# Five expert mixtures of a transformer kernel: weights loaded in the stage before, the router's product turned round, and VectorE's multiply by up in place of GpSimd's

## The chip, the cores and the metric

The kernel runs on one core of one Trainium2 chip. The metric is the device time of one execution, in microseconds (us), as the median of several runs. The engines are PE (TensorE, with PEld for its weight loads), DVE (VectorE), ACT (ScalarE), POOL (GpSimd) and SP (SyncE, which here only issues DMAs).

## What is computed

Four transformer layers on `x` of shape (2, 512, 128), fp32, each `x + attention(conditioning(x))` and then `x + ffn(conditioning(x))`, with a different kind of block every time. Five of these blocks are mixtures of 8 experts over all 1024 tokens. Four have the form below (`L1_cond`, `L2_cond`, `L2_cond2`, `L3_cond`; here called grouped), with M = 64 and one shared expert of width 128; `g` is one 64-vector per batch:

```python
logits_h = x @ wt.T
logits_g = jnp.repeat(g @ wg.T, s, axis=0)
logits = (logits_h + logits_g / GE_TEMP) / (1.0 + 1.0 / GE_TEMP)
scores = jax.nn.softmax(logits, axis=-1)
topk_w, topk_idx = jax.lax.top_k(scores, K)            # K = 2, then normed
gp = _leaky(jnp.einsum('th,ehm->etm', x, w_gate))      # max(v, 0.01 v)
up = jnp.einsum('th,ehm->etm', x, w_up)
y_all = jnp.einsum('etm,emh->eth', gp * up, w_down)
y = (selected y_all * topk_w).sum(1)
p = _leaky(x @ sw_gate) * (x @ sw_up) @ sw_down
y = y + p
```

The fifth (`L0_ffn`; here called rerouted) has 8 experts of width 128, silu in place of the leaky function, no `g` and no shared expert, and a small 8x8 similarity matrix that can move an expert's tokens to a similar one.

## The kernel before

The program is a list of stages written out by hand in `program`. A stage is a `Stage` with a `Block`: each engine runs its own list of instructions and then meets the others at a barrier, the Block's end; SP takes part in it, so a stage ends no sooner than SP has issued its DMAs. After the barrier POOL clears the stage's semaphores, one instruction each, before its own part of the next stage. The order on each engine is the order in which the code is written; there is no scheduler.

The names in the trace are those of the stages: l0b (attention), l0f (the rerouted mixture), l0s (`add_columns`), l0t (`rows_to_columns`), l1c (a grouped mixture), l1a, l1b (attentions), l1f (`phase_ffn`), l1t, l2c (grouped), l2a (`windowed_attention`), l2t, l2b (grouped), l2f_r (`route`), l2f_x, l2s, l2u, l3c (grouped), l3s and so on.

All five mixtures are the function `mixture`. Tokens lie along the free dimension (`x_cols`, 128 features by 1024 tokens, two halves h of N = 512). A step k is a chunk of 128 hidden units with one half: its gate and its up product are one matmul each, of 128x512 (L1604, L1605; an fp32 matmul is two in the trace's count, x2). A grouped mixture has K = 10 steps (two of the shared expert, eight of the experts), the rerouted one has 16. What the engines do in a grouped mixture:

- SP issues 11 loads at the stage's start (L1530 to L1548): router, group weights, `cond`, shared, gate and up in halves, down.
- PE runs 8 bf16 matmuls of `keep_busy` (L130), waits for the small loads and for DVE's spreading of `cond` (L1684), and then computes the logits as 16 fp32 matmuls of 8 columns: 8 with tokens stationary and the router moving (L1581), 8 for the group's part (L1583). Then come the steps. Ahead of step 8 (`TURN`) the routing weights are transposed (L1555). Then `spread` (L1565, routing weight to each hidden unit) and `out` (L1572, the down product).
- ACT writes 0.01 gate (L1632) and copies up out of PSUM into `us` (L1638) in each step.
- DVE runs the routing (L1687 to L1715: softmax, two maxima, norm) and between its parts `leak(k)`, the maximum of gate and 0.01 gate (L1676); later it scales by the routing weight (L1745).
- POOL multiplies each step by up: `hid * us` (L1666).

PSUM has three pairs of banks for gate and up, so PE starts step k only when step k-3 is out of PSUM:

```python
if k >= 3:
    pe.wait_ge(g_in, k - 2)      # the maximum of step k-3 is done
    pe.wait_ge(u_in, k - 2)      # up of step k-3 is copied (ACT)
```

## Time and profile before

| | us |
|---|---|
| runs of the kernel | 2384.43, 2387.2, 2387.54 (median 2387.2) |
| the profiled execution | 2376.99 |
| its span in the trace | 2375.2 |
| PE busy | 2014.5 (85%) |
| DVE busy | 1263.8 (53%) |
| ACT busy | 983.5 (41%) |
| POOL busy | 311.9 (13%) |
| mean granted PE clock | 0.914 |

The trace covers the profiled execution, which ran 10.2 us under the median of the three timed runs; 1.8 us of it lie outside the span. A busy PE is not a PE at its peak, since a matmul's record covers more than its turn. The granted clock is a share of 2.4 GHz: 1.00 is 2.4 GHz and 0.50 is 1.2 GHz.

### The profile page before, as it was taken

How to read it: one execution, taken by the hardware profiler on the slowest of the kernel's cores; microseconds unless marked ns; L12 is line 12 of the kernel's file. 1: busy time of each engine (PE TensorE's matmuls, PEld its weight loads, DVE VectorE, ACT ScalarE, POOL GpSimd, SP SyncE). 2: the span in 40 equal slices, each digit the busy share in tenths (PEclk: the TensorE clock that was granted, in tenths of full speed). 3: DMA queues.
4: the chain of work that ended last, by engine and by line, in shares of the span. 5: the costliest groups of instructions: out<-in, count | busy, mean ns of one | idle time of the engine just before them, and what ended most of it. 6: DMA issues, size and time to landing. Idle time of an engine off the chain costs nothing. (4 is left out here: it accounts for less than half of the span.)

```text
span 2375.2 us, 34963 instructions
## 1 busy us (share of the span) xinstructions
PE 2014.5 (85%) x11383; PEld 1128.8 (48%) x11448; DVE 1263.8 (53%) x3458; ACT 983.5 (41%) x2469; POOL 311.9 (13%) x484
## 2 busy tenths in 40 slices
PE   3799889969989866998598779988887887899698
...
DMA packets 87440, 85.31 MB, mean 36 GB/s; under 512 B 23702, under 2 KB 65082, under 8 KB 87290
## 3 DMA queue, kind: packets, MB, share of 16 engines
...
q8 instruction: 78, 1.28, 0.2%
...
## 5 line engine op out<-in xcount | busy, mean ns | idle before, releaser
L117 ACT ACT_TABLE_LOAD x40 | 51.3, 1283 | 242.4 <-PEq L90 242.3
L773 ACT ACTIVATE l1b_at_S<-l1b_at_S,l1b_at_nmax 128x513 f32<-128x513 f32 (+3 forms) x128 | 71.1, 556 | 58.1 <-DVE l1b_at_nmax L817 45.6
L773 ACT ACTIVATE l0b_at_S<-l0b_at_S,l0b_at_nmax 128x513 f32<-128x513 f32 (+3 forms) x128 | 71.2, 556 | 57.1 <-DVE l0b_at_nmax L817 45.9
L773 ACT ACTIVATE l0c_at_S<-l0c_at_S,l0c_at_nmax 128x513 f32<-128x513 f32 (+3 forms) x128 | 71.1, 556 | 45.7 <-DVE l0c_at_nmax L817 45.7
L773 ACT ACTIVATE l3b_at_S<-l3b_at_S,l3b_at_nmax 128x513 f32<-128x513 f32 (+3 forms) x128 | 71.2, 556 | 45.6 <-DVE l3b_at_nmax L817 45.5
L817 DVE CUSTOM_DVE_ANT_0 l1b_at_S<-l1b_at_psS,l1b_at_bias,l1b_nnull 128x512 f32<-128x512 f32 (+3 forms) x128 | 65.1, 547 | 46.5 <-PE l1b_at_psS L707 37.1
L817 DVE CUSTOM_DVE_ANT_0 l0b_at_S<-l0b_at_psS,l0b_at_bias,l0b_nnull 128x512 f32<-128x512 f32 (+3 forms) x128 | 65.1, 547 | 45.6 <-PE l0b_at_psS L707 37.2
L773 ACT ACTIVATE l0a_at_S<-l0a_at_S,l0a_at_nmax 128x512 f32<-128x512 f32 (+3 forms) x128 | 71.0, 555 | 44.0 <-DVE l0a_at_nmax L817 44.0
L2185 DVE TENSOR_TENSOR l2f_x_hid<-l2f_x_a,l2f_x_cb 128x512 f32<-128x512 f32 x64 | 44.3, 693 | 77.7 <-ACT l2f_x_a L2166 76.4
L2185 DVE TENSOR_TENSOR l3f_x_hid<-l3f_x_a,l3f_x_cb 128x512 f32<-128x512 f32 x64 | 44.3, 692 | 76.9 <-ACT l3f_x_a L2166 75.8
L817 DVE CUSTOM_DVE_ANT_0 l0c_at_S<-l0c_at_psS,l0c_T,l0c_nnull 128x512 f32<-128x512 f32 (+3 forms) x128 | 65.1, 547 | 36.8 <-PE l0c_at_psS L707 36.8
L817 DVE CUSTOM_DVE_ANT_0 l3b_at_S<-l3b_at_psS,l3b_T,l3b_nnull 128x512 f32<-128x512 f32 (+3 forms) x128 | 65.0, 546 | 36.7 <-PE l3b_at_psS L707 36.7
L817 DVE CUSTOM_DVE_ANT_0 l0a_at_S<-l0a_at_psS,l0a_T 128x512 f32<-128x512 f32 (+3 forms) x128 | 57.4, 486 | 41.4 <-PE l0a_at_psS L707 41.2
L2166 ACT ACTIVATE l2f_x_a<-l2f_x_psH,l2f_x_b 128x512 f32<-128x512 f32 x64 | 44.0, 687 | 76.8 <-PE l2f_x_psH L2138 76.8
L2166 ACT ACTIVATE l3f_x_a<-l3f_x_psH,l3f_x_b 128x512 f32<-128x512 f32 x64 | 44.0, 687 | 74.8 <-PE l3f_x_psH L2138 74.8
L2737 ACT ACTIVATE l3a_mix_Pm<-l3a_mix_ps,l3a_mix_nmax 128x256 f32<-128x256 f32 (+1 forms) x128 | 55.9, 444 | 42.6 <-DVE l3a_mix_nmax L2825 42.6
L2138 PE MATMUL l2f_x_psH<-Z,l2f_x_w 128*128 128x512 f32 x128 | 66.0, 609 | 4.2 <-DMA l2f_x_cb<-expert_weights 4.2
L2138 PE MATMUL l3f_x_psH<-cols,l3f_x_w 128*128 128x512 f32 x128 | 65.6, 605 | 4.2 <-DMA l3f_x_cb<-expert_weights 4.2
L2783 POOL TENSOR_TENSOR l3a_mix_Pm<-l3a_mix_Pm,l3a_mix_rinv 128x512 f32<-128x512 f32 (+1 forms) x64 | 59.1, 930 | 68.6 <-DVE l3a_mix_rinv L2832 68.2
L2825 DVE TENSOR_REDUCE l3a_mix_nmax<-l3a_mix_ps 128x2 f32<-128x512 f32 (+1 forms) x64 | 39.3, 613 | 49.0 <-PE l3a_mix_ps L2616 48.4
L2128 PE MATMUL l3f_x_psY<-l3f_x_hid,l3f_x_w 128*128 128x512 f32 x128 | 64.6, 596 | 0.0
L2128 PE MATMUL l2f_x_psY<-l2f_x_hid,l2f_x_w 128*128 128x512 f32 x128 | 64.6, 596 | 0.0
...
## 6 DMA issues: line engine op xcount, KB each, us to landing
...
```

Source lines behind the costliest of these rows:

```text
L117: act.activation(st.sb(f"table_{func.name}{n}", [P, 1])[:, :], x, func, scale=0.0)
L773: act.activation(x, x, ACT.Exp, bias=nmax[:, s % 2, qt, h:h + 1], scale=-1.0, accum_out=rsum[:, s % 2, qt, h:h + 1]).then_inc(probs, 1)
L817: dve.tensor_tensor_reduce(out=S[:, s % 2, qt, h, 1:1 + n], in0=psS[:, i % 2 * 2 + h, 0:n], in1=add, scale=-1.0, scalar=nnull[:, b * TPB + ...
L2128: pe.matmul(psY[:, h, :], w2s[:, s, f, :], hid[:, j % 4, :], start=False, stop=False, skip_group_check=True).then_inc(y_out, 1)
L2138: pe.matmul(psH[:, j % 4, :], w1s[:, s, f * P:(f + 1) * P], x_cols[:, h * N:(h + 1) * N], start=True, stop=True).then_inc(h_out, 1)
L2166: act.activation(a[:, j % 4, :], psH[:, j % 4, :], func, bias=b1s[:, s, f:f + 1]).then_inc(a_out, 1)
L2185: dve.tensor_tensor(hid[:, j % 4, :], a[:, j % 4, :], cb[:, s, h * N:(h + 1) * N], ALU.mult)\
L2737: act.activation(Pm[:, i % 4, h, lo:2 * P], ps[:, pair * 2 + h, lo:2 * P], ACT.Exp, bias=nmax[:, i % 4, h:h + 1], accum_out=rsum[:, i % 4, ...
L2783: pool.tensor_tensor(x, x, rinv[:, i % 4, :].unsqueeze(2).to_broadcast([P, 2, 2 * P - lo]), ALU.mult)\
L2825: dve.tensor_reduce(nmax[:, i % 4, :], ps[:, pair * 2:pair * 2 + 2, first(t) * P:2 * P], AX.X, ALU.max, negate=True).then_inc(maxed, 1)
```

## The change

- **Loads.** The weights of all mixtures get tiles that live as long as the program (`ExpertLoads`). Each mixture's loads are issued by SP in an earlier stage, at the end of its SP list: l0f's in the attention of l0b, l1c's in l0s, l2c's in the first part of l1f, l2b's in the first part of l2a, l3c's in l2f_r. Gate and up are loaded whole, so a grouped mixture has 9 loads in place of 11. There are ten more semaphores that live to the end of the program, and three fewer in each mixture.
- **Router.** The router's weights (128x8) are stationary and the tokens moving: two matmuls of 8x512, evacuated by DVE and ACT into `lt` (where the group's part, one 8x2 matmul, is added as a per-row scalar), and eight transposes that bring the logits back to 128x64. The fillers of `keep_busy` are gone. Step 0 stands between the router's matmuls and the transposes, step 1 behind them.
- **Multiply by up, in the grouped mixtures.** DVE multiplies by up straight out of PSUM behind its maximum. ACT's copy of up and POOL's multiply are gone; `u_in` now says that DVE has multiplied.
- **Place of the transposes of the routing weights.** `TURN` goes from 8 to 10 in the grouped mixtures (behind the last step) and to 9 in the rerouted one.

```diff
-def add_columns(nc, name, cols, rows, ident, add=True):
+def add_columns(nc, name, cols, rows, ident, add=True, early=None):
...
+        if early is not None:
+            @block.sync
+            def _(sp):
+                early(sp)
...
+class ExpertLoads:
...
+    def grouped(self, sp, n, I, pre):
+        first, rest = self.first_in[n], self.rest_in[n]
+        units = E * DH
+        sp.dma_start(self.router[:, :], I[pre + "wt"]).then_inc(first, 16)
+        sp.dma_start(self.group[:, :], I[pre + "wg"]).then_inc(first, 16)
+        sp.dma_start(self.gcol[:, :], I["cond_64_T"]).then_inc(first, 16)
+        sp.dma_start(self.shared[:, 0, :], I[pre + "sw_gate"]).then_inc(first, 16)
+        sp.dma_start(self.shared[:, 1, :], I[pre + "sw_up"]).then_inc(first, 16)
+        sp.dma_start(self.gate[:, 0:units], I[pre + "w_gate"]).then_inc(rest, 16)
+        sp.dma_start(self.up[:, 0:units], I[pre + "w_up"]).then_inc(rest, 16)
+        sp.dma_start(self.shared[:, 2, :], I[pre + "sw_down"]).then_inc(rest, 16)
+        sp.dma_start(self.down[:, 0:units // P, :], I[pre + "w_down"].rearrange("(c p) n -> p c n", p=P))\
+            .then_inc(rest, 16)
...
-    TURN = 8
+    TURN = K if leaky else 9
...
-            keep_busy(pe, ps[:, 0, :], C, 8)
-            pe.wait_ge(loaded, n_loads)
-            if group:
-                pe.wait_ge(gb_ready, 1)
-            for t in range(NT):
-                last = pe.matmul(L[:, t, :], x_cols[:, t * P:(t + 1) * P], ws[:, :], start=True, stop=not group)
-                if group:
-                    last = pe.matmul(L[:, t, :], gb[:, t // TPB, :], wc[:, :], start=False, stop=True)
-            last.then_inc(logits, 1)
...
+            pe.wait_ge(W.first_in[name], W.first[name])
+            if group:
+                pe.matmul(ps[0:E, 5, 0:B], W.group[:, :], W.gcol[:, :], start=True, stop=True).then_inc(g_ready, 1)
+            for h in range(B):
+                pe.matmul(ps[0:E, 6 + h, :], W.router[:, :], x_cols[:, h * N:(h + 1) * N], start=True, stop=True)\
+                    .then_inc(lt_out, 1)
+            products(0)
+            pe.wait_ge(lt_in, 2)
+            for t in range(NT):
+                last = pe.transpose(L[:, t, :], lt[:, t * P:(t + 1) * P], C.ident[0:E, 0:E])
+            last.then_inc(logits, 1)
+            products(1)
+            pe.wait_ge(W.rest_in[name], W.rest[name])
+            for k in range(2, K):
...
-                act.wait_ge(u_out, k + 1)
-                if k >= 3:
-                    act.wait_ge(p_in, k - 2)
-                act.activation(us[:, k % 3, :], ps[:, 2 * (k % 3) + 1, :], ACT.Copy).then_inc(u_in, 1)
+                if not leaky:
+                    act.wait_ge(u_out, k + 1)
...
-            for k in range(K):
+            for k in range(K if not leaky else 0):
                 pool.wait_ge(g_in, k + 1)
                 pool.wait_ge(u_in, k + 1)
                 pool.tensor_tensor(hid[:, k, :], hid[:, k, :], us[:, k % 3, :], ALU.mult).then_inc(p_in, 1)
...
                     dve.wait_ge(small, k + 1)
                     dve.tensor_tensor(hid[:, k, :], ps[:, 2 * (k % 3), :], hid[:, k, :], ALU.max).then_inc(g_in, 1)
+                    dve.wait_ge(g_in, k + 1)
+                    dve.wait_ge(u_out, k + 1)
+                    dve.tensor_tensor(hid[:, k, :], hid[:, k, :], ps[:, 2 * (k % 3) + 1, :], ALU.mult)\
+                        .then_inc(u_in, 1)
...
-            leak(*range(4, TURN))
+            leak(*range(4, K))
...
-        add_columns(nc, "l0s", Z, X, C.ident)
+        add_columns(nc, "l0s", Z, X, C.ident, early=lambda sp: W.grouped(sp, "l1c", I, "L1_cond_"))
```

PE's order in stage l1c before, from the stage's fillers to its first product; the pair L1581, L1583 stands eight times.

```order
L130 MATMUL l1c_ps<-filler,identb 128x512 x8
L1581 MATMUL l1c_ps<-l1c_ws,cols 128x8
L1583 MATMUL l1c_ps<-l1c_wc,l1c_gb 128x8
...
L1604 MATMUL l1c_ps<-cols,l1c_sw 128x512
L1605 MATMUL l1c_ps<-cols,l1c_sw 128x512
```

The same place with the change (L1604 and L1605 are the gate and the up product here too, `experts_` are the tiles that live on).

```order
L1609 MATMUL l1c_ps<-experts_gcol,experts_group 8x2
L1611 MATMUL l1c_ps<-cols,experts_router 8x512 x2
L1604 MATMUL l1c_ps<-cols,experts_shared 128x512
L1605 MATMUL l1c_ps<-cols,experts_shared 128x512
L1616 MATMUL l1c_ps<-ident,l1c_lt 128x8 x8
```

Sixteen matmuls of 8 columns have become one of 2, two of 512 and eight transposes, and step 0 has moved ahead of the logits.

DVE's order in l1c before, from the last routing operation to the scaling by the routing weights (L1676 is the maximum, L1739 the evacuation of the turned routing weights).

```order
L1710 RECIPROCAL l1c_den<-l1c_den 128x8
L1715 TENSOR_TENSOR l1c_r<-l1c_r,l1c_den 128x32x8
L1676 TENSOR_TENSOR l1c_hid<-l1c_ps,l1c_hid 128x512 x4
L1739 COPY l1c_cT<-l1c_ps 128x512
L1676 TENSOR_TENSOR l1c_hid<-l1c_ps,l1c_hid 128x512 x2
L1745 TENSOR_TENSOR l1c_hid<-l1c_hid,l1c_ps 128x512 x8
```

The same place with the change (L1708 is the maximum, L1711 the multiply by up; the pair stands six times here).

```order
L1750 RECIPROCAL l1c_den<-l1c_den 128x8
L1755 TENSOR_TENSOR l1c_r<-l1c_r,l1c_den 128x32x8
L1708 TENSOR_TENSOR l1c_hid<-l1c_ps,l1c_hid 128x512
L1711 TENSOR_TENSOR l1c_hid<-l1c_hid,l1c_ps 128x512
...
L1779 COPY l1c_cT<-l1c_ps 128x512
L1784 TENSOR_TENSOR l1c_hid<-l1c_hid,l1c_ps 128x512 x8
```

DVE has 20 operations of 128x512 for the ten steps where it had 10, and the evacuation stands behind all of them.

SP's list in stage l0s, which was empty before, with the change.

```order
L1501 DMA experts_router<-in_L_cond_wt 128x8
L1502 DMA experts_group<-in_L_cond_wg 64x8
L1503 DMA experts_gcol<-in_cond_T 64x2
L1504 DMA experts_shared<-in_L_cond_sw_gate 128x128
L1505 DMA experts_shared<-in_L_cond_sw_up 128x128
L1506 DMA experts_gate<-in_L_cond_w_gate 128x512
L1507 DMA experts_up<-in_L_cond_w_up 128x512
L1508 DMA experts_shared<-in_L_cond_sw_down 128x128
L1509 DMA experts_down<-in_L_cond_w_down 128x4x128
```

These nine have moved two stages ahead, from the head of l1c, where eleven stood.

## Rows read from the trace of the kernel before

**Rows 1.** Windows, one row per mixture stage (l0f to l3c); columns in line one.

```profile
core 0: us, PE busy (x) PEld busy (x) DVE busy (x) ACT busy (x) POOL busy (x), PEclk, DMA share, GB/s
711.17:768.39 57.22, 54.89 (x176) 25.01 (x176) 25.50 (x59) 22.99 (x39) 21.95 (x23) 0.96 0.09 28
772.93:820.45 47.52, 42.59 (x123) 22.07 (x124) 21.23 (x45) 14.88 (x25) 16.59 (x16) 0.86 0.08 22
1177.58:1223.67 46.09, 41.14 (x123) 20.93 (x124) 21.50 (x45) 14.88 (x25) 16.60 (x16) 0.89 0.08 22
1358.87:1405.20 46.33, 43.04 (x123) 22.09 (x124) 21.49 (x45) 13.59 (x24) 16.59 (x16) 0.83 0.08 22
1543.96:1591.01 47.05, 44.28 (x123) 22.64 (x124) 20.05 (x45) 13.59 (x24) 16.57 (x16) 0.81 0.08 22
```

**Rows 2.** Timeline, head of l1c: start, length, engine, operation, [idle before].

```profile
772.93 0.35 SPq L1530 DMA_DIRECT2D l1c_ws<-in_L_cond_wt  x1
...
774.25 0.58 SPq L1533 DMA_DIRECT2D l1c_gcol<-in_cond_T  x1
...
777.01 0.57 PE L1581 MATMUL l1c_ps<-l1c_ws,cols 128*128 128x8 f32 x2 [2.15 <-DVE l1c_gb L1684]
...
785.36 2.07 PE L1604 MATMUL l1c_ps<-cols,l1c_sw 128*128 128x512 f32 x2
785.47 0.22 DVE L1687 COPY l1c_s<-l1c_ps 128x64 f32<-128x64 f32 x1 [8.60 <-PE l1c_ps L1583]
...
791.49 1.02 PE L1604 MATMUL l1c_ps<-cols,l1c_gate 128*128 128x512 f32 x2
```

**Rows 3.** Windows around stages l0f, l1c, l2c, l3c (PEclk: granted clock).

```profile
711.00:714.60 3.60, 3.38 (x9) 1.13 (x9) 0.00 (x0) 1.49 (x2) 1.75 (x7) 0.50 0.50 151
773.00:775.00 2.00, 1.67 (x7) 0.65 (x8) 0.00 (x0) 1.42 (x2) 1.99 (x3) 1.00 0.05 6
...
777.00:785.30 8.30, 8.29 (x32) 7.93 (x32) 0.00 (x0) 0.00 (x0) 0.67 (x1) 0.50 0.39 107
...
788.80:790.60 1.80, 1.80 (x3) 0.67 (x2) 0.56 (x3) 0.60 (x1) 0.67 (x1) 0.50 0.00 0
...
1177.80:1179.60 1.80, 1.67 (x7) 0.58 (x6) 0.00 (x0) 1.28 (x2) 1.80 (x3) 1.00 0.06 3
1559.50:1562.00 2.50, 2.50 (x4) 1.00 (x3) 0.45 (x2) 1.16 (x2) 1.26 (x1) 0.50 0.00 0
```

**Rows 4.** Timeline, VectorE and GpSimd in the middle of stage l1c.

```profile
792.43 1.27 POOL L1666 TENSOR_TENSOR l1c_hid<-l1c_hid,l1c_us 128x512 f32<-128x512 f32 x1 [1.24 <-ACT l1c_us L1638]
...
792.57 1.21 DVE L1699 SCALAR_TENSOR_TENSOR l1c_r<-l1c_oh,l1c_s 128x64 f32<-128x64 f32 x1
...
799.28 0.43 DVE L1715 TENSOR_TENSOR l1c_r<-l1c_r,l1c_den 128x256 f32<-128x256 f32 x1
...
799.63 1.88 DVE L1676 TENSOR_TENSOR l1c_hid<-l1c_ps,l1c_hid 128x512 f32<-128x512 f32 x3
```

**Rows 5.** Timeline, the tail of stage l1c.

```profile
809.45 1.14 PE L1565 MATMUL l1c_ps<-l1c_cT,l1c_sel 32*128 32x512 f32 x8
...
819.85 0.60 ACT L1643 ACTIVATE Z<-l1c_ps 128x512 f32<-128x512 f32 x1 [12.53 <-PE l1c_ps L1572]
```

**Rows 6.** Timeline, stages l0s and l0t, and the last weight load of l1c.

```profile
768.65 0.86 PEld L275 LDWEIGHTS l0s_turned<-ident,Z 128*128 128x128 f32 x8 [1.73 <-issue]
...
770.95 0.86 PEld L250 LDWEIGHTS l0t_turned<-ident,X 128*128 128x128 f32 x8 [1.44 <-issue]
...
778.36 0.43 SPq L1548 DMA_DIRECT2D l1c_down<-in_L_cond_w_down  x1
```

**Rows 7.** Timeline, stage l0f: its first product and its first routing copy.

```profile
716.79 1.10 PE L1604 MATMUL l0f_ps<-cols,l0f_gate 128*128 128x512 f32 x2
716.97 0.23 DVE L1687 COPY l0f_s<-l0f_ps 128x64 f32<-128x64 f32 x1 [6.80 <-PE l0f_ps L1581]
```

**Rows 8.** Timeline, the first GpSimd instruction of the stage behind l1c.

```profile
822.75 0.12 POOL L1797 MEMSET l1a_own<- 128x32 f32 x1 [14.03 <-issue]
```

More of the change, by code:

```diff
@@ L583, in head_groups, with attend @@
     return ((0, 1),) if qt < 2 else ((0,), (1,))
[L586 removed]
+def attend(nc, name, qT, kT, v, C, span, mask=None, nnull=None, pnull=None, toeplitz=None, side=None, loads=None, copies=(), ahead=(),
+           early=None):
     per = P // span
@@ L645, in _ @@
                                 .then_inc(bias_in[pair % 2 * 2 + h], 16)
+            if early is not None:
+                early(sp)
             st.wait_ahead(sp, ahead)
@@ L1348, in _ @@
                 sp.dma_start(sim[:, 0, :], similarity).then_inc(loaded, 16)
+            if early is not None:
+                early(sp)
             st.load_ahead(sp, ahead)
@@ L1481, in mixture @@
+def mixture(nc, name, x_cols, W, dst, C, norm, temper=1.0, group=False, shared=False, similarity=False):
+    leaky = shared
     chunk = DH if leaky else P
@@ L1605, in _ @@
                 pe.matmul(ps[:, 2 * (k % 3) + 1, :], u, x, start=True, stop=True).then_inc(u_out, 1)
-            pe.wait_ge(d_in, 32 if leaky else 16)
-            pe.wait_ge(g_in, K)
-            pe.wait_ge(u_in, K)
+            pe.wait_ge(W.first_in[name], W.first[name])
[12 more added lines that the diff above has]
+            for k in range(2, K):
+                if similarity and k == 6:
+                    pe.wait_ge(mask_ready, 1)
+                    for t in range(NT):
+                        last = pe.matmul(cnt[:, 0, :], C.ones[:, :], oh1[:, t, :], start=t == 0, stop=t == NT - 1)
+                    last.then_inc(counted, 1)
+                if k == TURN:
+                    turn()
+                products(k)
+            if TURN == K:
+                turn()
+            pe.wait_ge(g_in, K - 1)
+            pe.wait_ge(u_in, K - 1)
             for k in range(first):
-                pe.wait_ge(p_in, k + 1)
+                pe.wait_ge(u_in if leaky else p_in, k + 1)
                 out(k)
@@ L3065, in program @@
         loads = BiasLoads(nc, life, ("l0c", "l0a", "l3b"))
+        W = ExpertLoads(nc, ctx, life, ("l0f", "l1c", "l2c", "l2b", "l3c"))
         bias_tables(nc, "tables", I, I["x"], X, (("L0_cond_", loads.table["l0c"]), ("L3_cond2_", loads.table["l3b"])),
```

169 lines of the change are left out of this document (80 added, 89 removed).

## The prediction

> **What bounds the kernel now.** I read the windows of the five mixture stages first, then the timeline of one grouped stage, l1c, from head to tail, and last the stages that are to host the moved loads. The five stages take 57.2, 47.5, 46.1, 46.3 and 47.1 us [rows 1], 244 of the span's 2375; nothing else is touched, so this is what the change can reach. Each grouped stage has a head, a middle and a tail.
>
> The head lasts 12.5 us. The stage starts at 772.93; the last small load, `gcol`, is issued at 774.25, DVE spreads it, and PE's first router matmul starts at 777.01. Sixteen fp32 matmuls of 8 columns then last until 785.36, when step 0 starts; DVE takes the logits at 785.47 [rows 2]. The granted clock was 1.00 for the fillers (773 to 775) and 0.50 from 777 until 790.6, that is, 1.2 GHz through the whole head and the first two steps [rows 3]: step 0 and 1 together took 6.1 us (785.36 to 791.49) [rows 2].
>
> In the middle DVE alternates between routing and maxima. A routing operation of 128x64 takes 0.22 us [rows 2] except when POOL multiplies: the one at 792.57 took 1.21 us and ended at 793.78, with POOL's at 793.70 [rows 4]. There are three such in a grouped stage. The routing weights are done at 799.71 [rows 4], and `spread` can start at 809.45; from there to the end of ACT's last copy, 820.45, it is 11.0 us [rows 5]. That tail isn't changed.
>
> **The change part by part.** I give every time as a distance from the stage's start.
>
> *Head.* PE has no load to wait for and starts after 0.25 us. The group's matmul costs at most 0.5. A router matmul has 512 moving columns, two passes like a gate matmul: a step (gate and up) at low clock is 3.4 us (four passes of 512 columns at 1.2 GHz are 1.71; in fp32 a matmul is two instructions of 512, and a pair of those takes about 0.86 at 2.4 GHz and 1.71 at 1.2, which gives the 6.1 us of the two steps above with the clock rising on the way). So both router matmuls cost 3.4 at 1.2 GHz and 1.7 at 2.4. This 8-row product isn't in the trace; I take the 128-row product's time as it stands, since the columns are the same, and see nothing below it. Then step 0 (1.7 or 3.4), in whose shadow DVE and ACT evacuate the logits (0.6 to 0.7 each, the time of 128x512 in rows 4 and 5), and eight transposes at about 0.13 (eight took 0.9 us of weight loads in l0s [rows 6]), 1.0 or 2.0.
>
> Which clock holds? Dense work at 1.2 GHz began at 711.2 in l0f and the clock was up at 714.6; in l1c it began at 785.4 and was up at 790.6 [rows 3]: 3.4 to 5.2 us, I take 4.4. l1c, l2b and l3c will start low: l2b and l3c have the lowest mean clock today, 0.83 and 0.81 [rows 1], and ahead of l1c PE has more than five near-idle microseconds (l1c's fillers were still at 1.00 five microseconds behind l0f, but it fell to 0.50 by 777). The rise then falls into step 0: start 0.25, group 0.5, router to 4.2, step 0 to 6.4, transposes to 7.4, logits at DVE at 7.6. In l2c the fillers ran at 1.00 [rows 3] and dense work will follow at once, so I take the high clock throughout: 5.2. Bounds: 5.2 for all if the clock is up everywhere, 9.7 if it rises only 4.4 us behind the router.
>
> The Trainium skill's page "TensorE: Matmul & The Clock Gate" (Part 4, PE-mode transpose) says that transposes do not count as busy time for the clock as matmuls do. By it l2c, with only l1t's transposes ahead of it, could start low too, which would cost 2.4 us; the window at 1177.8 says otherwise, though fillers stood in it.
>
> *Middle.* DVE now carries it. From the logits: 23 small routing operations at 0.25 (0.22 and the handover), 0.3 for ACT's exponential between them and 0.2 more for the 128x256 one, 6.2. Ten pairs of maximum and multiply: the maximum 0.69, its handover 0.04, and then the next instruction starts 0.6 later (three maxima took 1.88 in all [rows 4]), 1.33 a pair, 13.3. The evacuation of the turned weights 0.7. Handovers 0.0 to 0.3. Together 20.2. The multiply reads PSUM and one SBUF tile as the scaling L1745 does; I bound the pair at 1.2 below and 1.45 above, 1.3 us a stage either way. Does PE keep up? Step k waits for the pair of step k-3. Steps 0 to 2 are out by 11 us; step 9 can start when pair 6 is done, 15.4 after the logits, its product and the transposes take 2.8, and DVE's last three pairs take 4.0. So PE is hidden, but only by about a microsecond. ACT has one 0.6 operation a step, and POOL none. The three stalls behind POOL (1.0 each) are gone with its multiply; the sum above already has them at 0.22.
>
> Those stalls are the second place for a page. "SBUF — State Buffer" in the Trainium skill (the section on its two sides) says that a DVE operation with two SBUF inputs and a GpSimd operation that reads SBUF hold one port pair in turn, for the whole instruction. The equal ends in rows 4 agree. Were the stall a mere dependency instead, it would stay, and 3 us in each of four stages would be missing from the gain: 2367.5.
>
> *New lengths.* 7.6 + 20.2 + 11.0 = 38.8 for l1c, l2b and l3c, 36.4 for l2c. Against [rows 1]: 8.7, 7.5, 8.3 and 9.7 saved, 34.2.
>
> *The loads' new places.* In l0b, l1f, l2a and l2f_r SP has finished its own list long before the stage ends, and 4.8 us of issuing more is hidden by that: eleven loads took 5.86 us in l1c (772.93 to 778.79), so nine take 4.8 [rows 2, 6]. If a cover were missing, each would cost up to 4.8. In l0s it is missing. l0s starts at 768.65 and l0t at 770.95 [rows 6], 2.3 us for the whole stage; SP needs until 773.45, and with 0.3 for the barrier l0t starts at 773.75, 2.8 us late. PE, DVE, ACT and POOL all wait for SP there. l1c then starts at 775.7 with its first five loads issued by 771.6: landed.
>
> *The rerouted stage.* l0f's step 0 started 5.6 after the stage (716.79) and its logits were at 5.8 [rows 7]. Now the router at 0.25 runs low until the clock rises at 3.4 [rows 3], ends at 3.65, step 0 at 5.35, transposes at 6.3. The logits are 0.7 later, but one step of 1.7 is already done: PE's stream gains 5.6 + 1.7 - 6.3 = 1.0. PE sets the end there (54.9 of 57.2 busy [rows 1]). Bounds -0.5 and 2.0.
>
> *The end.* Ten semaphores more to clear. Behind l1c, POOL's first operation came 2.3 us after the stage's end [rows 5, 8], with 29 semaphores cleared in it: 0.07 each, 0.7 at the program's very end.
>
> Sum: 34.2 - 2.8 + 1.0 - 0.7 = 31.7 us. Against the profiled execution's own 2376.99 that gives 2345.3; the runs' median is 10.2 above that execution, and I put the saving on the median: 2387.2 - 31.7 = 2355.5.
>
> **The rivals.**
> - *The clock rises late* (8 rows of router weights don't lift it, and l2c starts low): logits at 9.7 in three stages and at 7.6 to 9.7 in l2c, 6.3 + 2.4 to 4.5 us. For it: in l1c the clock stayed at 0.50 all through the 8.3 us of 8-column matmuls [rows 3]; in l3c it was still low at 1562, 18 us into the stage [rows 3]. Against: the new router streams 512 columns a pass. About 2365.
> - *The clock is up early everywhere*: 2.4 less in three stages, 2348.
> - *The gain is handed back to SP*: every host stage, not l0s alone, is held by its nine issues, 4 x 4.8 = 19.2 more: 2374.7. Against it: those stages hold whole routings or parts of an attention of their own, and SP's list there is short.
> - *Slower*: without fillers and with holes between PE's steps, the clock stays at 1.2 GHz through whole grouped stages. Then PE is the bound: 0.8 + 3.4 for the router, ten steps 34, transposes 4, spreads and ten down products 22, about 64 us, 25 above my 38.8. It decides from 31.7 / 25 = 1.3 such stages of the four. Against it: the holes are well under a microsecond each, and the steps' total work stays above four fifths of the time.
> - *Nothing gained*: DVE's pairs cost so much more than 1.33 that the middle eats the head's gain. That would need 2.1 a pair; no DVE operation of this size takes more than 0.69.
>
> **How the numbers follow.** My forecast 0.68, clock late 0.20, early 0.05, handed back 0.02, nothing gained 0.02, slower 0.03. The range goes from the early clock (2348) less the lower price of the pairs, 2343, to the late one (2365) plus their upper price, 2370. Within 0.2% (4.8 us) is what a measurement of this kernel can't tell from no change. Faster 0.95, same 0.02, slower 0.03.
>
> **What the new profile would show.** Stage l1c of 38 to 39 us, its logits at 7 to 8; DVE with no operation of 128x64 above 0.3 us; DVE busy nearly without a gap from the logits to the evacuation; l0s 5.1 us long with the release from SP; l0f about a microsecond shorter. I am wrong if PEclk reads 0.50 beyond 9 us of a grouped stage, if DVE waits for PE in the last steps, or if a host stage other than l0s has grown.

## The result, and the profile after

The changed kernel takes 2356.8 us (median of 4 runs, 2354.6 to 2366.3), the kernel before beside it 2387.0: a ratio of 0.9883, 95% interval 0.9854 to 0.9912. That is 30.2 us less by the medians, where 31.7 were forecast, and 2355.5 as the time. Run again, the changed kernel took 2355.9 beside 2384.3 (ratio 0.9873, 0.9851 to 0.9896), 28.4 us less.

The profiled execution took 2358.74 us, 1.9 above its median. First the page: span, then the busy time of each engine.

```profile
span 2356.9 us, 34719 instructions
PE 1996.5 (85%) x11332; PEld 1091.8 (46%) x11332; DVE 1281.9 (54%) x3499; ACT 962.7 (41%) x2434; POOL 262.1 (11%) x444
```

Then windows of the changed kernel, one a stage: l0f, l0s, l0t, l1c, l1a, l2c, l2b, l3c. They answer to [rows 1], with the small stages and l1a added. The columns are those of [rows 1]; the last but two is the granted clock.

```profile
710.20:768.66 58.46, 55.91 (x164) 22.97 (x164) 27.63 (x60) 23.23 (x40) 22.29 (x22) 0.93 0.00 1
768.66:773.83 5.17, 1.07 (x8) 0.86 (x8) 1.28 (x2) 0.00 (x0) 0.00 (x0) 0.89 0.36 108
773.83:776.70 2.87, 1.94 (x8) 1.57 (x8) 0.69 (x1) 0.60 (x1) 0.00 (x0) 0.50 0.50 153
776.70:815.03 38.33, 34.36 (x98) 13.25 (x98) 24.94 (x55) 9.37 (x16) 4.03 (x6) 0.96 0.00 0
815.03:884.50 69.47, 44.52 (x168) 22.91 (x168) 36.05 (x60) 12.47 (x20) 0.59 (x3) 0.78 0.02 5
1176.30:1212.52 36.22, 33.07 (x98) 13.15 (x99) 24.93 (x55) 9.36 (x16) 4.04 (x6) 1.00 0.00 0
1348.80:1386.93 38.13, 35.01 (x98) 13.42 (x99) 24.95 (x55) 8.06 (x15) 4.04 (x6) 0.95 0.00 1
1526.00:1564.31 38.31, 35.14 (x98) 13.48 (x99) 24.95 (x55) 8.08 (x15) 4.03 (x6) 0.94 0.00 0
```

The grouped stages have 26 matmul instructions fewer each (124 by the code, of which [rows 1] shows 123, to 98: eight fillers and 32 for the short router matmuls are gone, fourteen for the new router came), GpSimd lost its ten multiplies (16.6 to 4.0 us), and VectorE gained them (21.2 to 24.9). l0s has more than doubled, and l1a, which the change does not touch, is 3.5 us longer.

The timeline of l1c, from its first matmul to the spread, in the changed kernel (start, length, engine, line, operation, and in brackets the idle time before and its end); it answers to [rows 2, 4, 5].

```profile
776.74 0.19 PE L1609 MATMUL l1c_ps<-experts_gcol,experts_group 64*8 64x2 f32 x2 [0.93 <-PEq L90]
776.86 3.17 PE L1611 MATMUL l1c_ps<-cols,experts_router 128*8 128x512 f32 x4
...
781.88 0.66 PE L1616 MATMUL l1c_ps<-ident,l1c_lt 8*128 8x8 f32 x8
...
782.57 0.22 DVE L1727 COPY l1c_s<-l1c_ps 128x64 f32<-128x64 f32 x1 [2.98 <-PE l1c_ps L1616]
...
788.06 0.23 DVE L1739 SCALAR_TENSOR_TENSOR l1c_r<-l1c_oh,l1c_s 128x64 f32<-128x64 f32 x1
...
793.16 0.42 DVE L1755 TENSOR_TENSOR l1c_r<-l1c_r,l1c_den 128x256 f32<-128x256 f32 x1
...
793.51 0.68 DVE L1708 TENSOR_TENSOR l1c_hid<-l1c_ps,l1c_hid 128x512 f32<-128x512 f32 x1
...
794.83 0.68 DVE L1708 TENSOR_TENSOR l1c_hid<-l1c_ps,l1c_hid 128x512 f32<-128x512 f32 x1
795.06 1.10 PE L1604 MATMUL l1c_ps<-cols,experts_gate 128*128 128x512 f32 x2 [0.61 <-DVE l1c_hid L1711]
...
800.99 0.69 DVE L1711 TENSOR_TENSOR l1c_hid<-l1c_hid,l1c_ps 128x512 f32<-128x512 f32 x1
801.16 1.88 PE L1593 MATMUL l1c_ps<-l1c_hid,experts_shared 128*128 128x512 f32 x4
802.97 1.14 PE L1586 MATMUL l1c_ps<-l1c_cT,l1c_sel 32*128 32x512 f32 x8
```

Read it in three steps. The logits reach DVE 5.9 us after the stage's start (before: 12.5). The routing operation that took 1.21 us in [rows 4] takes 0.23. A pair of maximum and multiply repeats after 1.32 us (793.51, 794.83), PE waits for DVE at 795.06, and the spread (L1586) starts at 802.97, 20.4 behind the logits (before: 24.0).

Head is the time from a stage's start to the logits at DVE, middle from there to the spread. The lengths of whole stages below run from a stage's first instruction to the next one's (l1a's from its first instruction on a compute engine, DVE's memset; SP's first load is issued 0.2 us before that in the kernel before and 0.5 in the changed one), with a second profile of each kernel (their runs are among the experiments):

| us | before | before, again | after | after, again |
|---|---|---|---|---|
| l0f | 57.5 | 57.4 | 58.5 | 58.6 |
| l0s + l0t | 4.3 | 4.3 | 8.1 | 8.0 |
| l1c | 47.9 | 47.9 | 38.3 | 38.4 |
| l1a | 65.9 | 66.0 | 69.5 | 69.4 |
| l2c | 46.3 | 44.2 | 36.2 | 36.2 |
| l2b | 46.6 | 46.0 | 38.2 | 38.1 |
| l3c | 47.3 | 45.9 | 38.3 | 36.2 |
| l0a | 194.7 | 197.8 | 194.6 | 198.0 |
| l3a | 380.5 | 386.4 | 386.6 | 386.2 |
| l3f | 145.1 | 147.8 | 147.7 | 147.3 |
| span | 2375.2 | 2385.2 | 2356.9 | 2359.7 |

On the means of two, the grouped stages gain 36.1 us; l0f gives back 1.1, l0s and l0t 3.7, l1a 3.5. That leaves 27.8, beside 30.2 and 28.4 by the medians. The mean spans differ by less, 21.9 us: l3a, l2a and l3f are 3.0, 1.1 and 1.1 us longer on these means, and the next section asks whether that is the change's doing.

### The profile page after: what moved, and what is told of

It reads as the page before. It is cut to its first block and busy times, and to the rows that moved or that the text cites. A ratio compares the mean times of both kernels' runs of the same rounds, so it can differ in the third digit from the quotient of the medians.

```text
span 2356.9 us, 34719 instructions
## 1 busy us (share of the span) xinstructions
PE 1996.5 (85%) x11332; PEld 1091.8 (46%) x11332; DVE 1281.9 (54%) x3499; ACT 962.7 (41%) x2434; POOL 262.1 (11%) x444
## 5 line engine op out<-in xcount | busy, mean ns | idle before, releaser
L781 ACT ACTIVATE l0b_at_S<-l0b_at_S,l0b_at_nmax 128x513 f32<-128x513 f32 (+3 forms) x128 | 71.1, 556 | 57.2 <-DVE l0b_at_nmax L825 45.9
L781 ACT ACTIVATE l1b_at_S<-l1b_at_S,l1b_at_nmax 128x513 f32<-128x513 f32 (+3 forms) x128 | 71.1, 557 | 57.1 <-DVE l1b_at_nmax L825 45.9
L825 DVE CUSTOM_DVE_ANT_0 l1b_at_S<-l1b_at_psS,l1b_at_bias,l1b_nnull 128x512 f32<-128x512 f32 (+3 forms) x128 | 65.2, 547 | 45.8 <-PE l1b_at_psS L715 37.4
L825 DVE CUSTOM_DVE_ANT_0 l0c_at_S<-l0c_at_psS,l0c_T,l0c_nnull 128x512 f32<-128x512 f32 (+3 forms) x128 | 65.0, 546 | 36.7 <-PE l0c_at_psS L715 36.7
L825 DVE CUSTOM_DVE_ANT_0 l3b_at_S<-l3b_at_psS,l3b_T,l3b_nnull 128x512 f32<-128x512 f32 (+3 forms) x128 | 65.0, 546 | 36.7 <-PE l3b_at_psS L715 36.7
L825 DVE CUSTOM_DVE_ANT_0 l0a_at_S<-l0a_at_psS,l0a_T 128x512 f32<-128x512 f32 (+3 forms) x128 | 57.4, 486 | 41.4 <-PE l0a_at_psS L715 41.2
L2775 ACT ACTIVATE l3a_mix_Pm<-l3a_mix_ps,l3a_mix_nmax 128x256 f32<-128x256 f32 (+1 forms) x128 | 56.0, 445 | 45.9 <-DVE l3a_mix_nmax L2863 45.9
```

The lines of the kernel that those rows point to most:

```text
L781: act.activation(x, x, ACT.Exp, bias=nmax[:, s % 2, qt, h:h + 1], scale=-1.0, accum_out=rsum[:, s % 2, qt, h:h + 1]).then_inc(probs, 1)
L825: dve.tensor_tensor_reduce(out=S[:, s % 2, qt, h, 1:1 + n], in0=psS[:, i % 2 * 2 + h, 0:n], in1=add, scale=-1.0, scalar=nnull[:, b * TPB + ...
L2775: act.activation(Pm[:, i % 4, h, lo:2 * P], ps[:, pair * 2 + h, lo:2 * P], ACT.Exp, bias=nmax[:, i % 4, h:h + 1], accum_out=rsum[:, i % 4, ...
```

## The experiments

**Both kernels again.** The two first profiles differ by only 18.3 us, 12 less than the medians, and l3a and l3f looked as if the change had made them longer. No edit.

> The changed kernel once more, nothing else. Time: 2356.8 us within 0.3%. The question is the stages that the change does not touch but that grew in its first profile against before: l1a 65.9 to 69.5 us (clock 0.87 to 0.78), l3a 380.5 to 386.6, l3f +2.6, l2a +1.3, l1f +1.0, together some 15 us that take back part of the 37 us won in the grouped stages. Theory 1 (the granted clock of those stages differs from one execution to the next): this profile has other lengths in them, l1a or l3a nearer to before's by over 2 us. Theory 2 (the change moves these stages against the clock's rhythm, always the same way): l1a 69.5 and l3a 386.6 again within 0.5 us.

> The kernel before once more, nothing changed, for a second profile of it. Its first profiled execution was 10 us under its median, and the changed kernel's profiles show l1a, l3a and l3f longer by 3.6, 6 and 2.6 us than it. Theory 1 (those stages differ from one execution to the next, and the first profile of before was a fortunate one): l3a between 381 and 387 and not 380.5 again, l3f 145 to 148. Theory 2 (the change lengthens them): l3a 380.5, l3f 145.1, l1a 65.9 again within 0.5. Both: 2385 us within 0.3%, and the five mixture stages 57.5, 47.9, 46.3, 46.6 and 47.3 within 1.5 each.

The changed kernel: 2355.9 us, 0.9873 of before. Before: 2383.2 us, 0.9994 (0.9978 to 1.0010), with a profiled execution of 2387.05. Windows of before's second profile: l1a, l3a, l3f.

```profile
824.90:890.90 66.00, 41.29 (x168) 21.81 (x168) 36.01 (x60) 12.47 (x20) 0.60 (x3) 0.87 0.02 6
1595.20:1981.60 386.40, 318.29 (x2057) 184.63 (x2058) 163.60 (x519) 152.52 (x409) 117.10 (x119) 0.92 0.04 10
2231.10:2378.90 147.80, 133.78 (x326) 58.09 (x326) 52.26 (x96) 47.82 (x70) 0.00 (x0) 0.91 0.19 58
```

Neither theory of the first expectation holds alone. l3a and l3f are as long here as in the changed kernel, so neither needs the change to be that long, and before's first profiled execution had short ones. That the change adds nothing to them on average is not shown: l3f was near 145 in two of the three profiles of kernels without the early loads, and in one of the eleven with them. l1a is 66.0 again, and 69.4 in the changed kernel again: those 3.5 us are the change's doing.

**The old multiply in the new stage.** In the grouped stages ACT copies up, GpSimd multiplies, and the turn stands before step 8:

```diff
-    TURN = K if leaky else 9
+    TURN = 8 if leaky else 9
@@ scalar
-                if not leaky:
-                    act.wait_ge(u_out, k + 1)
+                act.wait_ge(u_out, k + 1)
...
@@ gpsimd
-            for k in range(K if not leaky else 0):
+            for k in range(K):
@@ vector, leak()
-                    dve.tensor_tensor(hid[:, k, :], hid[:, k, :], ps[:, 2 * (k % 3) + 1, :], ALU.mult)\
-                        .then_inc(u_in, 1)
```

> The changed kernel with the old multiply in the grouped stages: ACT copies the up product out of PSUM, GpSimd multiplies, the turn of the weights stands before step 8 again. Early loads and new router stay. Theory 1 (the multiply's part adds to the rest): from the logits to the spread a grouped stage takes before's 24.0 us instead of 20.4, four times 3.6 = 14 more: 2371. Theory 2 (before's 24.0 held low-clock steps of PE and not only DVE's three stalls; with steps 0 and 1 out early the stalled DVE would have the weights at 11.8 us behind the logits, PE's steps 7, 8, 9 and the turn would follow, spread at 19.4): the part is worth nothing or minus 1.0 a stage: 2353 to 2357. Both expect DVE operations of 128x64 of 1.2 us again.

Measured: 2359.0 us, ratio 0.9890 (0.9867 to 0.9913), beside 0.9873 for the changed kernel measured beside it: no difference that can be told. The stalls are back, four of them in l1c, each beside a GpSimd multiply. Three of them are operations of 128x64, the fourth is one of 128x8 that takes 1.20 us. The first of them in the timeline, GpSimd and DVE:

```profile
786.11 1.27 POOL L1697 TENSOR_TENSOR l1c_hid<-l1c_hid,l1c_us 128x512 f32<-128x512 f32 x1 [5.36 <-DVE l1c_hid L1707]
786.18 1.27 DVE L1304 TENSOR_TENSOR l1c_oh<-l1c_s,l1c_m 128x64 f32<-128x64 f32 x1
```

But the middle is 20.9 us in all four stages, not 24.0 (theory 1) and not 19.4 (theory 2). Given the new head, moving the multiply to DVE is worth 0.5 us a stage, 2 in all. In the routing part four stalls of 1.05 us stand against four multiplies of 0.69, and the routing weights come 1.3 us later here (12.3 behind the logits, 11.0 in the changed kernel). From there to the spread it is 8.6 us here and 9.4 in the changed kernel, where DVE still has six multiplies: that hands 0.8 back. l1c's head, which stands ahead of the multiply, is 7.4 us in this profile, since the clock rose 6.0 us into the stage. And l1a is 65.5 us here, 3.9 less than in the changed kernel.

**The multiply alone**, put into the kernel before (the same lines the other way round).

> The kernel before with only the multiply moved: in the grouped stages DVE multiplies by up out of PSUM behind its maximum, ACT copies nothing, GpSimd multiplies nothing, the turn stands behind the last step. Old loads, old router, fillers. Theory 1 (adds): head 12.5 as before, then 20.4 instead of 24.0, and the first two steps at low clock cost DVE at most 1 of it: 2.6 to 3.6 less in four stages, 2373 to 2377. Theory 2 (PE's low-clock steps set before's 24.0, not DVE): under 1 us a stage, 2383 to 2387.

Measured: 2379.2 us, ratio 0.9968 (0.9950 to 0.9985): 5.1 us less by the medians, 7.6 by the ratio. The middles are 22.7, 22.8, 21.7 and 22.8. So 1.3 to 2.4 us of the 3.1 that the middle gained (23.5, the mean of before's eight, to 20.4) stay away as long as the head is the old one: there PE does steps 0 and 1 after the logits and at the low clock, and DVE waits for them. The expectation had this at 1 at most. l1a is 69.4 in this kernel as well.

**The old router in the new stage**: fillers and sixteen short matmuls, with early loads and DVE's multiply.

```diff
-            for h in range(B):
-                pe.matmul(ps[0:E, 6 + h, :], W.router[:, :], x_cols[:, h * N:(h + 1) * N], start=True, stop=True)\
-                    .then_inc(lt_out, 1)
-            products(0)
...
+            keep_busy(pe, ps[:, 0, :], C, 8)
+            for t in range(NT):
+                last = pe.matmul(L[:, t, :], x_cols[:, t * P:(t + 1) * P], W.router[:, :], start=True, stop=not group)
+                if group:
+                    last = pe.matmul(L[:, t, :], gb[:, t // TPB, :], W.group[:, :], start=False, stop=True)
```

> The changed kernel with the old router in all five mixture stages: eight fillers, then per 128 tokens a matmul with x_cols stationary and 8 columns moving (two in the grouped stages, sixteen in all). Early loads and DVE's multiply stay. Theory 1 (the sixteen short matmuls cost 8.3 us behind fillers of 2 us, as before, since the clock falls there): logits at 10.5 to 10.8 instead of 5.9, 4.6, 6.5, 6.6, that is 19 us in four stages, and 1 to 1.5 a stage more for two steps at low clock: 2376 to 2382. Theory 2 (without the wait for loads between fillers and router the clock stays at 1.00 and they cost half, 4.2): logits at 6.5, 2358 to 2361.

Measured: 2378.5 us, ratio 0.9964 (0.9945 to 0.9982): theory 1's time, 22.5 above the changed kernel, by another split than it said. The heads are 9.5, 8.0, 9.5 and 7.4 (mean 8.6; changed kernel 5.9 in its first profile and 5.4 in the second, before 11.7), the middles 22.0 to 22.8 (mean 22.5). The timeline of PE in l1c's head:

```profile
780.33 3.57 PE L130 MATMUL l1c_ps<-filler,identb 128*128 128x512 bf16 x8 [0.93 <-PEq L90]
783.69 0.43 PE L1613 MATMUL l1c_ps<-experts_router,cols 128*128 128x8 f32 x2
...
787.23 0.40 PE L1615 MATMUL l1c_ps<-experts_group,l1c_gb 64*128 64x8 f32 x2
787.55 0.59 PE L1613 MATMUL l1c_ps<-experts_router,cols 128*128 128x8 f32 x2
...
789.65 2.07 PE L1605 MATMUL l1c_ps<-cols,experts_shared 128*128 128x512 f32 x2
```

The clock is up at 784.1, just behind the router's start. A pair of short matmuls then starts every 0.32 us, and 3.9 us behind that start the pairs slow to 0.52 and step 0 (2.07) runs low. The router's sixteen take 5.9 us instead of 8.3. So the new head is worth 2.7 us a stage up to the logits and 2.0 in the middle (against the first profile), 19 us in all. Step 0 is out before the logits there and the clock stays up. The edit takes three things back at once, the turned product, the missing fillers and the place of step 0, and no run tells them apart. l0f gives back 1.2 of them: it is 57.3 here and 58.5 with the new router.

What the early loads are worth follows from this run and the one before it, which differ in them and in the place of l0f's turn alone: the grouped stages are 181.0 and 169.7 us, 11.3 less, and l0s and l0t 3.8 more, so 7.5. The medians differ by only 0.8, with an interval of some 4 us on each, and other stages of the second profile are longer (l0a by 2.9, l2a by 3.1). The 7.5 us are therefore what the lengths say, and the times do not confirm them.

**l1c's weights in tiles of their own**, so that SP issues them in l0b:

```diff
-        W = ExpertLoads(nc, ctx, life, ("l0f", "l1c", "l2c", "l2b", "l3c"))
+        W = ExpertLoads(nc, ctx, life, ("l0f", "l2c", "l2b", "l3c"))
+        V = ExpertLoads(nc, ctx, life, ("l1c",), "own_")
-                         lambda sp: W.rerouted(sp, "l0f", I, "L0_ffn_"))
+                         lambda sp: (W.rerouted(sp, "l0f", I, "L0_ffn_"), V.grouped(sp, "l1c", I, "L1_cond_")))
-        add_columns(nc, "l0s", Z, X, C.ident, early=lambda sp: W.grouped(sp, "l1c", I, "L1_cond_"))
+        add_columns(nc, "l0s", Z, X, C.ident)
```

> The changed kernel with a second set of weight tiles for l1c alone, so that its nine loads are issued in l0b behind l0f's and no longer in l0s. Theory 1 (SP's issues hold l0s, and the idle PE behind them costs l0t and the head their clock): l0s 5.2 to 2.3 us, l0t 2.9 to 2.0, l1c's head 5.9 to 4.6 as in l2c: 5.1 less than the changed kernel, 2351 (ratio to before 0.985). Theory 2 (only the issues themselves): 2.9 less, 2353, l0t and the head as they are. If the eighteen issues in l0b outlast that stage, l0b grows by up to 5 and the gain is gone: 2356.

Measured: 2351.1 us, ratio 0.9860 (0.9844 to 0.9876). Windows of l0s, l0t and l1c:

```profile
769.50:771.70 2.20, 1.06 (x8) 0.82 (x8) 1.28 (x2) 0.00 (x0) 0.00 (x0) 1.00 0.00 0
771.70:773.70 2.00, 1.06 (x8) 0.86 (x8) 0.69 (x1) 0.60 (x1) 0.00 (x0) 1.00 0.00 0
773.70:810.50 36.80, 33.08 (x98) 13.15 (x98) 24.98 (x56) 9.36 (x16) 4.04 (x6) 1.00 0.00 1
```

Theory 1 holds: l0s takes 2.3, l0t 2.0, l1c's head 4.6, the clock is at 1.00 from l0s to l1c's end, and the three stages are 5.4 us shorter together. l0b is 231.1 (230.6 and 231.3 in the changed kernel): eighteen issues are hidden there. The intervals of this run and of the changed kernel's overlap, as they do in the fillers and the split multiply below, so for these the stages' lengths decide and not the medians.

**Fillers in l0s** (sixteen, behind its transposes, loads left where they are).

```diff
+            if fill is not None:
+                keep_busy(pe, spare[:, :], fill, 16)
```

> The changed kernel with sixteen fillers behind l0s's transposes, in the 4 us in which PE waits for SP's nine issues. Theory 1: the clock stays at 1.00, l0t takes 2.0 instead of 2.9 and l1c's logits come at 4.6 instead of 5.9; l0s stays 5.2: 2.2 less, 2354. Theory 2 (l1c's own router and step 0 lift the clock as soon anyway, and l0t's loss is its own): under 1 us. A rival: the fillers run at 0.50 and take 6.9 us, l0s grows to 8: plus 3.

Measured: 2354.3 us, ratio 0.9862 (0.9844 to 0.9880). l0s takes 5.2, l0t 2.0 and l1c's head 4.6: 2.2 us less by the lengths, as theory 1 has it. The run also separates the two prices of l0s: 2.9 are SP's, 0.9 and 1.3 are the clock that PE loses while it waits for SP.

**Fillers ahead of l1a's load** (ten, on a spare bank).

```diff
+                keep_busy(pe, spare[:, :], C, 10)
                 pe.wait_ge(loaded, 16)
```

> The changed kernel with ten fillers (128x512 bf16 matmuls on a spare bank) ahead of PE's wait for l1a's weights, where PE is idle for 4.4 us. Theory 1 (l1a grew from 65.9 to 69.4 in all profiles of kernels in which this idle time is 3.4 us or more, since its first matmuls then run at a granted clock of 0.50): clock 1.00 in the first 8 us of l1a, l1a 65.9, 3.5 less: 2353. Theory 2 (the clock falls for another reason, further back): l1a 69.4, fillers take 0.43 each instead of 0.21 and delay the first matmul by up to 1.5: 2356 to 2358.

Measured: 2350.4 us, ratio 0.9846 (0.9829 to 0.9864). First two rows of the changed kernel at l1a's start (windows of 2 us), then two of this kernel, the second of them the whole stage from SP's first load on.

```profile
817.00:819.00 2.00, 1.25 (x2) 0.73 (x3) 0.00 (x0) 0.00 (x0) 0.01 (x1) 0.51 0.03 3
819.00:821.00 2.00, 2.00 (x3) 0.77 (x3) 0.00 (x0) 0.60 (x1) 0.00 (x0) 0.50 0.03 3
```

```profile
820.10:822.10 2.00, 2.00 (x6) 0.95 (x5) 0.00 (x0) 1.11 (x2) 0.00 (x0) 1.00 0.03 3
816.09:881.33 65.24, 41.88 (x178) 21.15 (x179) 36.05 (x60) 12.49 (x21) 0.59 (x3) 0.90 0.02 6
```

Theory 1 holds: with the clock at 1.00, l1a takes 64.7 us by the measure of the table (65.2 from SP's first load on) and not 69.4. In the changed kernel it starts at the low clock, behind 4.4 us without a matmul (3.2 in before). What PE waits for is the load of `l1a_w`, first in before, then in the changed kernel:

```profile
823.02 3.27 PE L1811 MATMUL l1a_qkv_ps<-Z,l1a_w 128*128 128x512 f32 x7 [3.21 <-DMA l1a_w<-in_L_attn_w_qkv]
```

```profile
817.75 2.93 PE L1847 MATMUL l1a_qkv_ps<-Z,l1a_w 128*128 128x512 f32 x3 [4.42 <-DMA l1a_w<-in_L_attn_w_qkv]
```

SP issues it 0.54 us behind ACT's last copy (0.25 in before), and the matmul starts 3.25 us behind the issue (2.33 in before). So 0.3 of the 1.2 us more are a later issue and 0.9 a longer way from the issue to PE; why it is longer is not settled. Nor does the idle time alone decide: PE was idle for 3.21, 3.29 and 3.28 us in before, before again and the old multiply, with l1a at 65.5 to 66.0, for 3.41 in the multiply alone, with 69.4, and for 3.23 in the split multiply below, with 67.4. What goes with the length, over all fourteen profiles, is how long the clock was low within l1a's first 10 us: 6.8 us in those at 68.7 to 69.5, 3.4 us in the two at 67.4 and 68.0, and not at all in those at 64.7 to 66.0.

Of the change's parts it is DVE's multiply that l1a's length goes with. In the eight profiles of kernels in which DVE multiplies in every step, and l1a has no fillers, l1a takes 68.0 to 69.5 us, the kernel before with the multiply alone among them. In the three in which GpSimd multiplies in every step it takes 65.5 to 66.0, and in the split multiply 67.4. Why that is so is not settled.

**A multiply that nobody waits for.** GpSimd multiplies two scratch tiles behind each maximum:

```diff
+            if leaky:
+                pool.memset(us[:, :, :], 0.0).then_inc(made, 1)
+                pool.wait_ge(made, QUAD + 2)
+                for k in range(K):
+                    pool.wait_ge(g_in, k + 1)
+                    pool.tensor_tensor(us[:, 2, :], us[:, 0, :], us[:, 1, :], ALU.mult).then_inc(p_in, 1)
+                    pool.wait_ge(p_in, k + 1)
```

> The changed kernel; in the grouped stages GpSimd also multiplies two scratch tiles in SBUF (128x512, zeros) behind each of DVE's ten maxima, and nobody waits for its result. Theory 1 (port: DVE's operations with two SBUF inputs wait while GpSimd reads SBUF): DVE operations of 128x64 of 0.5 to 1.3 us return at three or four places a stage, the middle grows from 20.4 by 1 to 4 us, in all 4 to 14: 2360 to 2370. Theory 2 (the stalls of before were a dependency on GpSimd's product, or on ACT's copy): no 128x64 operation above 0.3, middle 20.4, 2356.

Measured: 2366.0 us, ratio 0.9919 (0.9906 to 0.9933), 9 to 10 above the changed kernel (7.5 of it by the middles). The timelines of the two engines in l1c, GpSimd first:

```profile
788.18 1.27 POOL L1700 TENSOR_TENSOR l1c_us<-l1c_us 128x512 f32<-128x512 f32 x1 [4.32 <-DVE l1c_hid L1715]
790.54 1.27 POOL L1700 TENSOR_TENSOR l1c_us<-l1c_us 128x512 f32<-128x512 f32 x1 [1.09 <-DVE l1c_hid L1715]
```

```profile
788.63 0.91 DVE L1304 TENSOR_TENSOR l1c_oh<-l1c_s,l1c_m 128x64 f32<-128x64 f32 x1
...
790.43 0.69 DVE L1718 TENSOR_TENSOR l1c_hid<-l1c_hid,l1c_ps 128x512 f32<-128x512 f32 x1
...
791.28 0.61 DVE L1310 TENSOR_TENSOR l1c_oh<-desc,l1c_place 128x64 f32<-128x64 f32 x1
```

GpSimd's first ends at 789.45, DVE's routing operation at 789.54; the second at 791.81 and 791.89. DVE's multiply at 790.43, with one input in PSUM, runs beside GpSimd's and keeps its 0.69. The middles are 22.2 to 22.5, 1.8 to 2.1 a stage more. Since nobody waits for these products, the stalls are no dependency: theory 1.

**A multiply split between the engines.** DVE in steps 0 to 3, beside the routing; ACT and GpSimd from step 4 on; turn before step 7.

```diff
-    TURN = K if leaky else 9
+    TURN, SPLIT = (7, 4) if leaky else (9, 0)
@@ scalar
-                if not leaky:
+                if k >= SPLIT:
...
@@ gpsimd
-            for k in range(K if not leaky else 0):
+            for k in range(SPLIT, K):
@@ vector, leak()
+                    if k < SPLIT:
```

> The changed kernel; in the grouped stages DVE multiplies only in steps 0 to 3, beside its routing, and from step 4 on ACT copies the up product and GpSimd multiplies as before the change; the turn stands before step 7. Theory 1 (in the changed kernel DVE is the bound of the middle, six pairs of 1.33 behind the routing weights; the three or four stalls came only from multiplies beside two-SBUF routing operations, which the hybrid doesn't have): routing weights 11.0 behind the logits as now, then the turn 1.0 and three steps of PE 5.2, two down products 1.9: spread at 19.0 to 19.2 instead of 20.4, 5 to 5.6 us less in all: 2351. Theory 2 (PE, not DVE, holds the middle): 20.4 again, 2356. Either way no 128x64 operation above 0.3 us.

Measured: 2349.9 us, ratio 0.9852 (0.9825 to 0.9879). The middle is 19.56 in all four stages, 0.85 less, where 1.2 to 1.4 were expected. So DVE did hold the middle of the changed kernel: there PE's last wait for it ends 12.5 us behind the logits (795.06), here 9.9. From that wait on PE is without a hole up to the spread in both kernels. Its timeline from the turn on:

```profile
794.59 1.04 PE L1576 MATMUL l1c_ps<-ident,l1c_r 128*128 128x128 f32 x8
795.46 1.02 PE L1604 MATMUL l1c_ps<-cols,experts_gate 128*128 128x512 f32 x2
...
800.61 1.88 PE L1593 MATMUL l1c_ps<-l1c_hid,experts_shared 128*128 128x512 f32 x4
802.42 1.14 PE L1586 MATMUL l1c_ps<-l1c_cT,l1c_sel 32*128 32x512 f32 x8
```

That is 0.85 x 4 = 3.4 us; l1a is 2.0 us shorter in this profile, for the reason given above. The rest of the 6 us that the medians differ by is not explained by this and lies within their intervals.

**Fillers ahead of the output projections** of l1a, l1f and l2a (ten each).

```diff
+            keep_busy(pe, spare[:, :], C, 10)
             if n_loads:
                 pe.wait_ge(loaded, n_loads)
```

> The changed kernel with ten fillers ahead of the wait for the weights in the last stage of l1a, l1f and l2a (PE is idle there for 9.0 and 4.7 us in l1a and l2a, and runs its sixteen 128x128 matmuls and all of l2t and l2b's router and step 0 at a granted clock of 0.50). Theory 1 (the fillers lift the clock before the weights land): in l2a 1.9 less, l2t 2.0 instead of 2.9, l2b's logits at 4.6 instead of 6.5, in l1a about 1.5 less: 4.7 to 6 us, 2351. Theory 2 (ten fillers from 0.50 are too few to lift it): l2b's head 6.5, at most 1 us less: 2356.

Measured: 2349.5 us, ratio 0.9857 (0.9831 to 0.9882). Right for l2a: the clock rises behind its ten fillers, l2t takes 2.0 and l2b's head 4.6, 3.9 us less with l2a's own 1.1. Wrong for l1a, 0.4 less only. And l2c lost what it had: its head takes 6.2 instead of 4.6, with its router at 0.50 though l1t had run at full clock. l1f itself is 1.2 us shorter (56.8), since its projection takes 7.8 us instead of 9.9, so l1f and l2c together lose 0.5 and not 1.7. PE's rows, l2a's fillers and l2b's router, then l2c's router:

```profile
1338.78 4.43 PE L130 MATMUL l2a_o_spare<-filler,identb 128*128 128x512 bf16 x10 [0.54 <-PEq L90]
...
1348.53 1.88 PE L1611 MATMUL l2b_ps<-cols,experts_router 128*8 128x512 f32 x4
```

```profile
1174.23 1.07 PE L250 MATMUL l1t_turned<-ident,X 128*128 128x128 f32 x8 [1.03 <-PEq L90]
...
1176.34 3.30 PE L1611 MATMUL l2c_ps<-cols,experts_router 128*8 128x512 f32 x4
```

**All together**: the split multiply, l1c's own tiles, l1a's fillers and those of the output projections.

> The hybrid multiply, l1c's own tiles, the fillers ahead of l1a's load and those in the last stages of l1a, l1f and l2a, all together on the changed kernel. If the parts add (minus 5.3 for the hybrid, 4 to 5 for the tiles, 5 to 6 for l1a's fillers, 4.7 to 6 for the last stages where they lift the clock): 2335 to 2341. If the clock gained in one stage is lost in another and only the parts that take time out of DVE and SP stay: 2346 to 2350.

Measured: 2340.7 us (2337.4 to 2341.7), ratio 0.9810 (0.9784 to 0.9836): faster than both kernels, 44 us under before and 15 to 16 under the change. Windows of l1c, l1a and l2c:

```profile
772.70:808.10 35.40, 32.85 (x99) 13.24 (x100) 20.99 (x49) 12.57 (x22) 11.55 (x12) 1.00 0.00 1
808.10:873.60 65.50, 46.75 (x188) 23.20 (x189) 36.04 (x60) 12.50 (x21) 0.59 (x3) 0.87 0.02 6
1164.60:1201.60 37.00, 34.49 (x98) 13.29 (x98) 20.99 (x49) 12.57 (x22) 11.55 (x12) 0.95 0.00 0
```

It is at the upper end of what was expected: l2b's head takes 4.6 us as well, but l2c's 1.7 us stay lost, and the split is worth 3.4, not 5.3.

## Why the prediction was right, point by point

- **Clock and head.** Forecast 7.6 in three stages and 5.2 in l2c; measured 5.9, 6.5, 6.6 and 4.6. The mechanism held in this profile: three low starts, l2c high. The size was off by 0.6 to 1.7, most in l1c. The group matmul took 0.19 (0.5 assumed), the eight transposes 0.66 (1.0), and in l1c the clock rose 2.8 us into the stage; in l2b and l3c it rose 4.2 and 4.4 us in, as forecast (4.4). Part of it is luck: the same l3c began at full clock in the changed kernel's second profile (4.6) and in three of the eight variants with the new router, and the same l1c had its clock rise later and took 7.4 to 7.5 in three variants. By the page "TensorE: Matmul & The Clock Gate" of the Trainium skill (Part 4) l2c could have started low. Behind l1t's transposes it ran at 1.00 in eight of the ten profiles with the new router, and low only in the two that have fillers ahead of l1f's projection.
- **Middle.** Forecast 20.2 (18.9 to 21.5 by its bounds); measured 20.40 in all four. The pair was 1.32 (1.33 assumed), no routing operation of 128x64 was above 0.23, PE waited for DVE in steps 6 and 7 (0.79 and 0.61), and DVE did not wait for PE in the last steps. But the end of the sum was not what it said. DVE's chain, evacuation included, ends 19.7 us behind the logits (802.27), 0.5 sooner than forecast. The spread waits 0.7 more for PE, which runs steps 7 to 9, the turn and the two down products of the shared expert (L1593) without a hole from 795.06. The forecast left those two products out, so that PE looked hidden "by about a microsecond". The two errors nearly cancel. Nor did the text ask how much of the gain needs the multiply: 0.5 us a stage of it does.
- **Port.** The Trainium skill's page "SBUF — State Buffer" (on its two sides) agrees with the run of the idle multiply: only operations with two SBUF inputs were held, to within 0.1 us of GpSimd's end.
- **Tail.** 11.0 forecast, 11.0 measured.
- **Grouped stages together.** 34.2 forecast, 36.1 measured on the means of two profiles.
- **l0s.** 2.8 forecast for SP's nine issues, 2.9 measured. Missing in the forecast was that PE's wait for them costs the clock: 0.9 in l0t and 1.3 in l1c's head. The other stages that got loads are not held by them: SP is done with them 7.1, 9.2 and 5.4 us into l1f, l2a and l2f_r, whose first parts end 43.7, 25.5 and 9.4 us in. l2a is 1.1 us longer on the means, but not for its loads: in the first pair of profiles its first part is 0.7 us shorter than before, and the growth comes over 90 us later.
- **l0f.** Forecast 1.0 gained, measured 1.1 lost: the one term with the wrong sign. About half of the 1.0 was there at first: the spread starts 36.2 us after the stage's start (36.8 before), and 36.3 and 36.7 in the second profiles. Then the clock falls. Windows of the changed kernel:

```profile
746.00:748.00 2.00, 1.14 (x8) 0.34 (x8) 0.38 (x1) 0.28 (x1) 1.26 (x1) 1.00 0.03 8
748.00:750.00 2.00, 1.64 (x2) 0.30 (x2) 2.00 (x4) 0.00 (x0) 0.00 (x0) 0.69 0.00 0
750.00:752.00 2.00, 2.00 (x9) 0.52 (x8) 0.10 (x1) 0.00 (x0) 0.00 (x0) 0.50 0.00 0
```

  The last part of l0f took 22.0 us in every profile with the new router and 20.4 in every one with the old, the early loads in place or not. The holes on both sides of the spread (0.8 each) are in both. So it goes with the new router; why the clock falls just there is not settled.
- **l1a.** Not in the forecast at all: 3.5 us. The forecast looked at other stages for SP's lists only, and not for the clock where l1a follows a mixture. By the lengths DVE's multiply gives 2 us in the four grouped stages and goes with a loss of 3.5 to 3.9 in l1a. The medians do not show that loss: the kernel with the old multiply and the changed one can't be told apart (2359.0 and 2355.9).
- **The end.** 0.7 forecast; from the last transfer's issue to the span's end it is 4.4 us instead of 4.05, 0.4.
- **The sum.** 31.7 forecast. The grouped stages gave 2 more, l0f, l0t and l1a took 6.5 that were not foreseen; by the lengths 27.4 stays, by the medians 28 to 30. The forecast was near because its errors had both signs. None of the rivals came about: no stage but l0s was held by its loads, and PEclk read 0.50 for no more than 4.4 us at the start of any grouped stage in the changed kernel's first profile.
